# Vision tower on one core: weight jobs and softmax steps reordered in the first turns

**Profiler page.** How to read it: one execution, slowest core, us unless ns; L and a number is a source line. 1 busy time by engine, 2 the same in 40 slices (tenths; PEclk the granted TensorE clock), 3 DMA queues, 4 the chain that set the end, 5 groups by cost and what they waited for, 6 DMA issues and landing times.

```text
span 2924.4 us, 61984 instructions
## 1 busy us (share of the span) xinstructions
PE 2812.7 (96%) x16932; PEld 1398.0 (48%) x16932; DVE 2473.8 (85%) x8771; ACT 1918.3 (66%) x5982; POOL 1973.7 (67%) x1735
## 2 busy tenths in 40 slices
PE   6778799999999999999999999999999999999987
PEld 5665344444444444444444444444444444444433
DVE  8997788888888888888888888888888888888874
ACT  7887766666666666666666666666666666666662
POOL 4542677776677766777677776777767777777763
PEclk9999899999999999999999999999999999999999
DMA  7884677666666666666666666666666666666762
GB/s 232 232 214 140 139 152 144 150 148 153 149 143 150 145 155 148 147 149 147 155 146 149 148 147 151 148 150 149 146 154 144 149 149 148 148 151 147 143 132 65
DMA packets 1220851, 442.64 MB, mean 151 GB/s; under 512 B 1167120, under 2 KB 1175568, under 8 KB 1220640
## 3 DMA queue, kind: packets, MB, share of 16 engines
q1 hardware_dynamic: 1220640, 440.69, 67.2%
HBM read 88.22 MB, written 67.11 MB: 53 GB/s over the span
## 4 chain that ended last, share of the span: by engine, by line
PE 89%; DVE 4%; ACT 2%; issue 2%; DMA 1%; POOL 1%; SPq 0%; ACTq 0%; DVEq 0%; POOLq 0%
PE bank_b L1765 45%; PE bank_a L1765 22%; PE bank_c L1765 11%; PE score L1730 4%; PE pv L1754 3%; PE kps L565 2%; PE pv L1869 1%; DVE z L496 1%; ACT probs L1335 1%; DVE z L495 1%; PE pv L1825 0%; PE bank_c L1825 0%; DVE u L469 0%; POOL probs L1244 0%; DMA tok_h<-kout 0%
## 5 line engine op out<-in xcount | busy, mean ns | idle before, releaser
L1335 ACT ACTIVATE probs<-probs,negmax 128x128 f32<-128x128 f32 x2048 | 789.8, 387 | 238.1 <-DVE negmax L1487 238.0
L1248 POOL TENSOR_TENSOR p_hl<-probs,p_hl 128x512 f16<-128x512 f32 x512 | 613.9, 1199 | 342.4 <-ACT p_hl L1344 338.7
L1244 POOL TENSOR_TENSOR probs<-probs,rsum 128x512 f32<-128x512 f32 x512 | 556.5, 1087 | 219.2 <-DVE rsum L1498 219.2
L1765 PE MATMUL bank_a<-qkv_hi,xt 128*128 128x512 f16 x2048 | 652.3, 380 | 2.0 <-DMA xt<-xy_hl 2.0
L1765 PE MATMUL bank_b<-b_hi,yt 128*128 128x512 f16 x2016 | 630.8, 379 | 0.0
L1487 DVE CUSTOM_DVE_ANT_0 probs<-score,table,scal 128x128 f32<-128x128 f32 x2048 | 595.8, 347 | 34.8 <-issue 33.4
L1344 ACT ACTIVATE p_hl<-probs 128x512 f16<-128x512 f32 x512 | 319.8, 625 | 413.9 <-POOL probs L1244 413.9
L1541 DVE TENSOR_TENSOR heads<-rope_a,heads 128x512 f16<-128x512 f32 x320 | 409.1, 1294 | 30.0 <-ACT heads L1365 29.9
L1765 PE MATMUL bank_b<-o_hi,at_hi 128*128 128x512 f16 x1024 | 389.1, 380 | 1.5 <-ACT at_hi L1350 1.5
L1765 PE MATMUL bank_b<-o_lo,at_hi 128*128 128x512 f16 x1024 | 389.0, 380 | 0.0
L1765 PE MATMUL bank_a<-qkv_lo,xt 128*128 128x512 f16 x1024 | 388.9, 380 | 0.0
(11 more groups left out here) (219 smaller groups left out, 4533.0 us busy)
## 6 DMA issues: line engine op xcount, KB each, us to landing
hin<-tok_h SPq DMA_DIRECT2D x64, 512.0 KB, 3.3
r<-tok_h SPq DMA_DIRECT2D x64, 512.0 KB, 3.9
out_dram<-r SPq DMA_DIRECT2D x63, 512.0 KB, 2.9
tok_h<-kout SPq DMA_DIRECT2D x60, 512.0 KB, 6.1
probs_t<-p_hl SPq DMA_TRANSPOSE x512, 3.1
xc<-in_x_dram SPq DMA_DIRECT2D x32, 128.0 KB, 5.1
raw_a<-in_L_attn_wq_dram SPq DMA_DIRECT2D x4, 1024.0 KB, 10.2
raw_b<-in_L_attn_wo_dram SPq DMA_DIRECT2D x8, 512.0 KB, 4.5
```

The source lines that it names most:

```text
L1244: TT(x, x, rsum[:, u % 4].unsqueeze(2).to_broadcast([P, GR, T]), ALU.mult).then_inc(s_norm, 1)
L1248: TT(p_hl[:, u % 2, 1], probs[:, u % 4], p_hl[:, u % 2, 0], ALU.subtract).then_inc(s_plo, 1)
L1335: ins = A(probs[:, u % 4, g], probs[:, u % 4, g], ACT.Exp, bias=negmax[:, u % 4, g:g + 1], scale=-1.0, accum_out=sums[:, u % 4, g:g + 1])
L1765: ins = MM(bank, x(c), w[:, c, cols], start=(c == 0 and i == 0), stop=(c == KC - 1 and i == 2))
```

**Old kernel.**

| | us |
|---|---|
| median of 3 runs (2924.61 to 2926.28) | 2926.06 |
| profiled execution, its own time | 2926.02 |
| span of the profiled execution | 2924.4 |
| TensorE busy | 2812.7 (96%) |
| VectorE busy | 2473.8 (85%) |
| GpSimd busy | 1973.7 (67%) |
| ScalarE busy | 1918.3 (66%) |

**Computes.**

```python
h = _L0_tok_ref(log_dt, x, B, inv_A_real, A_imag, 1024)       # (64, 128, 1024)
h = h + _L0_attn_ref(_layernorm(h), wq, wk, wv, wo)
h = h + _L0_ffn_ref(_layernorm(h), W_base, b_base, lora_A, lora_B, router_W, router_b, domain_prior, active)

# attention: 32 query heads, 8 key heads of 32 channels, s = 128
q, k = rope(hidden @ wq.T), rope(hidden @ wk.T);  v = hidden @ wv.T
scores = einsum('bhqd,bhkd->bhqk', q, k) / sqrt(32)
attn = softmax(where(allowed, scores, NEG));  out = einsum('bhqk,bhkd->bhqd', attn, v) @ wo.T
# feed-forward
y = x @ W_base.T + b_base + sum over 4 active experts of alpha * (x @ A.T) @ B.T * 2
```

**Patch.** The ten output jobs ahead of the first scores become six; the other four and the 16 base jobs go into turn 0, in slots of 2, 2, 2, 3, 3, 3, 3 and 2 jobs behind the eight groups of scores, with other PSUM banks. The maximum of the base weight is reduced and spread one group later. In turns 0 and 1 VectorE takes the maxima of group u+1 before it inverts the sums of group u and writes low parts, and ScalarE takes the exponentials of group u before the high part of group u-1 or u-2. In the same turns the 24 matmuls of the second query projection are split as 3 ahead of the fourth group's scores, 9 behind them and 12 behind the fifth group's scores; before it was 15 ahead of the fourth group's scores and 9 behind them. Two jobs' conversions move from one list position to another ahead of these turns.

```diff
     MID = J_O + 6
+    LATE = MID + 6
+    per_slot = (2, 2, 2, 3, 3, 3, 3, 2)
+    SLOTS = [(LATE + sum(per_slot[:k]), LATE + sum(per_slot[:k + 1])) for k in range(8)]
...
-        return (j - MID) % 4 if j < J_B else 2 + (j - J_B) % 3
+        return (0, 1, 2, 3, 4, 2, 3, 2, 3, 2)[j - MID] if j < J_B else 2 + (j - J_B + 1) % 3
...
             if b == -1 and k == "last":
-                Prep.high(act, MID + 4, J_B)
+                Prep.high(act, MID + 4, LATE)
             if b == 0 and k != "norm" and k != "last":
-                Prep.high(act, J_B + 2 * k, J_B + 2 * k + 2)
+                Prep.high(act, *SLOTS[k])
...
                 if b == -1 and k == "last":
                     low(MID, MID + 4)
-                    dve.wait_ge(s_sums, NO)
-                    V.tensor_reduce(mx[:, 2:3], part_max[:, 0:NO], AX_X, ALU.max).then_inc(s_mx, 1)
-                    columns(2)
                 if b == -1 and k == "end":
-                    low(MID + 4, J_B)
-                if b == 0 and k == 0:
+                    low(MID + 4, LATE)
+                if b == 0 and k == 1:
                     powers(2)
...
                 if b == 0 and isinstance(k, int):
-                    low(J_B + 2 * k, J_B + 2 * k + 2)
+                    low(*SLOTS[k])
+                if b == 0 and k == 0:
+                    dve.wait_ge(s_sums, NO)
+                    V.tensor_reduce(mx[:, 2:3], part_max[:, 0:NO], AX_X, ALU.max).then_inc(s_mx, 1)
+                    columns(2)
...
-            Prep.turn(pe, MID, J_B)
+            Prep.turn(pe, MID, LATE)
...
+                ahead = isinstance(b, int) and b in (0, 1)
...
                 if attention:
+                    if ahead:
+                        exps(4)
                     probs_high(b, 3)
-                    exps(4)
+                    if not ahead:
+                        exps(4)
...
                 if attention:
+                    if ahead:
+                        maxima(5)
                     invert(b, 4)
                     early(4)
-                    maxima(5)
+                    if not ahead:
+                        maxima(5)
...
-                    if u == 0 and not some(b):
+                    if not some(b):
+                        prep.turn(pe, *prep.slots[u])
+                    if u == 1 and not some(b):
                         prep.spread(pe, 2)
-                    if not some(b):
-                        prep.turn(pe, prep.jb + 2 * u, prep.jb + 2 * u + 2)
...
-                if qkv:
-                    q(1, 0, 5)
+                spare = attention and not finish
+                if qkv:
+                    q(1, 0, 1 if spare else 5)
 
                 if attention:
                     scores(3)
                 if qkv:
-                    q(1, 5, 8)
+                    q(1, 1 if spare else 5, 4 if spare else 8)
...
                 if attention:
                     scores(4)
+                if qkv and spare:
+                    q(1, 4, 8)
```

More of the change, by code:

```diff
@@ L662, in prepare_weights @@
         done_a, done_c, done_score, done_pv = last_a + 1, last_c + 1, (last[0] + 1, last[1] + 1), last[4] + 1
-        jb, jend, mid = J_B, J_END, MID
+        jb, jend, mid, slots = J_B, J_END, MID, SLOTS
         @staticmethod
@@ L720, in act_open @@
             nc.scalar.activation(lbt, ps_b[:, :, :].rearrange("p a b -> p (a b)"), ACT.Copy).then_inc(s_lbt, 1)
-            Prep.high(act, 6, 14)
+            Prep.high(act, 6, 16)
             nc.scalar.activation(prs[:, :], prs[:, :], ACT.Ln).then_inc(s_pr, 1)
@@ L730, in act_after @@
         def act_after(act):
-            Prep.high(act, 14, MID)
+            Prep.high(act, 16, MID)
             act.wait_ge(s_scal[3], 1)
@@ L840, in begin @@
                 TS(prs[:, :], ps_p[:, 0], 1e-12, None, ALU.add).then_inc(s_pr, 1)
-                low(4, 10)
+                low(4, 12)
             def after():
-                low(10, J_O)
+                low(12, J_O)
                 dve.wait_ge(s_ps, 2)
@@ L1393, in turn @@
                 if attention:
+                    if ahead:
+                        exps(2)
                     probs_high(b, 0)
-                    exps(2)
+                    if not ahead:
+                        exps(2)
                 early(2)
@@ L1410, in turn @@
                 if attention:
+                    if ahead:
+                        exps(3)
                     probs_high(b, 2)
-                    exps(3)
+                    if not ahead:
+                        exps(3)
                 early(3)
@@ L1430, in turn @@
                 if attention:
+                    if ahead:
+                        exps(4)
                     probs_high(b, 3)
-                    exps(4)
+                    if not ahead:
+                        exps(4)
                 early(4)
                 if attention:
+                    if ahead:
+                        exps(5)
                     probs_high(b, 4)
-                    exps(5)
+                    if not ahead:
+                        exps(5)
                 early(5)
@@ L1445, in turn @@
                 if attention:
+                    if ahead:
+                        exps(6)
                     probs_high(b, 5)
-                    exps(6)
+                    if not ahead:
+                        exps(6)
                 early(6)
@@ L1452, in turn @@
                 if attention:
+                    if ahead:
+                        exps(7)
                     probs_high(b, 6)
-                    exps(7)
+                    if not ahead:
+                        exps(7)
                 early(7)
@@ L1593, in turn @@
                     heads_low(b, 3)
+                    if ahead:
+                        maxima(1)
                     early(0)
-                    maxima(1)
+                    if not ahead:
+                        maxima(1)
                 if qkv:
@@ L1603, in turn @@
                 if attention:
+                    if ahead:
+                        maxima(2)
                     invert(b, 0)
                     early(1)
-                    maxima(2)
+                    if not ahead:
+                        maxima(2)
                     invert(b, 1)
@@ L1620, in turn @@
                 if attention:
+                    if ahead:
+                        maxima(3)
                     invert(b, 2)
                     early(2)
-                    maxima(3)
+                    if not ahead:
+                        maxima(3)
                 if qkv:
@@ L1642, in turn @@
                 if attention:
+                    if ahead:
+                        maxima(4)
                     invert(b, 3)
                     early(3)
-                    maxima(4)
+                    if not ahead:
+                        maxima(4)
                 if qkv:
@@ L1679, in turn @@
                 if attention:
+                    if ahead:
+                        maxima(6)
                     invert(b, 5)
                     early(5)
-                    maxima(6)
+                    if not ahead:
+                        maxima(6)
                 if qkv:
@@ L1690, in turn @@
                 if attention:
+                    if ahead:
+                        maxima(7)
                     invert(b, 6)
                     early(6)
-                    maxima(7)
+                    if not ahead:
+                        maxima(7)
                     early(7)
```

**After the run.** The kernel now needs 0.67% more time.

The change makes the kernel slower: 2943.41 us median (2942.44 to 2945.64, 4 runs) against 2925.34 us (2923.08 to 2926.28, 4 runs) for the kernel before on the same chip. The ratio is 1.0067, 95% interval 1.0055 to 1.0079, or 18.1 us. The span of the profiled execution went from 2924.4 to 2940.8 us.

A forecast was written before the change was run, and what follows sets the result against it. TensorE, busy 96% of the span, was taken to bound the kernel. The terms -6.0 + 3.7 - 7 - 1 - 1 gave about -11 us, cut to -10 us for transposes: 2916 us, range 2905 to 2923 us.

The forecast's parts named there:

- the handing round: First attention turn: loop of maxima, exponentials, high part, low part; maxima before low parts saves 7 of TensorE's 12.1 us waiting.
- The first scores 6.0 us earlier: Ahead of the first scores: six output jobs instead of ten bring those scores about 6.0 us earlier.
- The four jobs back for 3.7 us, and room for them in the first attention turn: First attention turn: four returning output jobs cost TensorE 3.7 us; ScalarE and VectorE have room for their conversions.
- About 1 us less half-clock work: First attention turn: 1 us of TensorE's work at half clock goes, as moved products fill the holes.
- The second attention turn, 1 us to be won: Second attention turn: waits for maxima (2.4 us) and the turned input (2.0 us) lose perhaps 1 us together.
- The way to the other side: Slots of three jobs on three banks add 5 us waits, half clock 12 us more against 11 saved; 2932 us.
- 1 us taken off for transposes behind later base jobs: Transposes that now wait for later base jobs: 1 us taken off the gain, from about 11 to 10 us.
- What TensorE saves or loses early goes to the end: Whatever TensorE saves before its work becomes dense, from the third turn on, reaches the kernel's end nearly undiminished.

**Why the prediction was wrong.**

2916 us was forecast, with a 0.08 chance of slower; 2943.41 us was measured.

- **The main cause.** In the first attention turn VectorE was to take the next group's maxima before it writes the low parts of the weight jobs, and I said that this cuts the handing round open and frees 7 of TensorE's 12.1 us of waiting. This step failed. It ties the engines together instead. TensorE issues the next jobs right behind each group of scores, and each job needs a bank that only an earlier job's low part sets free; a low part behind the next maxima can't be written before TensorE has come to those scores, with the products of the projections in between (21 in each of the first two slots, 9 to 12 in the next three). While TensorE computes, VectorE stands at the maxima (15.3 us of waiting in front of maxima in this turn, 1.6 us before), and while VectorE takes the maxima and writes the low parts, TensorE stands with further products behind it. TensorE's waits for low parts in this turn grew from 12.1 to 21.0 us, and the turn from 40.5 to 60.4 us. Putting VectorE's old order back in that turn alone brought 2943.41 down to 2930.23 us; the new order alone, in an otherwise unchanged kernel, cost 9.9 us (2933.83 us); and moving only the low parts in front of the maxima again, with the inverted sums still behind, gave 2931.08 us. With the softmax ahead (VectorE's maxima and ScalarE's exponentials both taken earlier) in this turn alone, on top of the moved jobs and products, the time rose from 2.4 to 13.3 us above before, 10.8 of the 18.1 us.
- That a ready operation waits behind one that isn't ready is in line with the Trainium skill, "Perfetto Trace Analysis", section "Tensor Engine Instruction (MATMUL, LD_WEIGHTS)": "ACT/DVE/GPSIMD are strict FIFO." This trace agrees: low parts whose high parts were finished at 278.28 us began at 285.99 us, behind maxima that started at 283.69 us.
- **The first scores 6.0 us earlier.** Right: counted from the first job that closes the turn ahead, they came 5.7 us earlier (5.8 instead of 11.6 us). But 2.1 us of it came back at once: in all six kernels with only six jobs ahead, the second job of the turn's first slot waits 2.1 us for a low part, whichever order VectorE has, and the forecast put this at nothing.
- **The four jobs back for 3.7 us, and room for them in the first attention turn.** Wrong. With the jobs and products moved but no softmax ahead the kernel took 2926.40 us, no measurable difference (ratio 0.9998 to 1.0017). The four jobs took 5.0 us there, as one ran at half speed; the waits for low parts were 12.5 us, not fewer than before; and the 72 products of the turn took 18.6 us instead of 16.2, the slowest of them behind the fifth scores at a granted clock of 0.63. The 5.7 us won ahead of the turn came back as 7.8 us inside it (48.3 against 40.5 us). Whether slots of three jobs on three banks keep the waits there was not separated from the rest.
- **About 1 us less half-clock work.** Wrong in sign. With the same jobs and products TensorE was busy 39.3 us in the turn with the new softmax order and 35.6 us without it: 3.7 us more for the same instructions, at granted clocks of 0.82 and 0.89.
- **The second attention turn, 1 us to be won.** Wrong in sign. The waits for maxima (2.4 us) went, but the wait for the next turn's turned input rose from 2.0 to 6.8 us, and the turn took 38.1 instead of 36.6 us up to the first product behind that wait. The chain of waits passes there from ScalarE's exponentials over the high and low part of the probabilities to GpSimd's low part of the normalised rows and the transpose behind it. With the new order ScalarE takes the next exponentials ahead of the high part, and GpSimd stood 3.55 us for it, 1.95 us before. With the softmax ahead in the first of these two turns only, TensorE's wait was 2.0 us again and the time 2937.46 us, 4.8 us nearer to before. That size is uncertain: the intervals overlap, and by the profiled executions this turn was 2.0 us shorter and the whole from the first closing job on 0.4 us.
- **The way to the other side** was named as 2932 us: rounds that wait for all low parts, and half clock over the moved products. The symptom was right, the reason mostly not. The added waits come from VectorE's order and not from three jobs on three banks, as they appear with two jobs on three banks too; and with the products back in their old place the kernel still took 2940.54 us. A smaller share of the moved products in the half-clock work is not excluded, as the intervals of these two kernels overlap.
- **1 us taken off for transposes behind later base jobs.** No run shows this by itself.
- **What TensorE saves or loses early goes to the end.** Right, but with the other sign: of the 18.2 us that the span grew from the first closing job on, 15.8 had arisen by the first product of the third attention turn, and none was won back behind it.

In sum, by the medians: 10.8 us for the softmax ahead in the first attention turn, 4.8 us for the second, 2.4 us for the moved jobs and products, together the 18.1 us. The split between the two turns is as uncertain as the 4.8 us.

GpSimd's timeline after, in the second attention turn (start, us, instruction, idle before and its releaser), shows the wait of 3.55 us and the low part of the rows that follows it:

```profile
350.28 1.16 POOL L1252 TENSOR_TENSOR p_hl<-probs,p_hl 128x512 f16<-128x512 f32 x1 [3.55 <-ACT p_hl L1349]
...
354.29 2.12 POOL L1267 TENSOR_TENSOR xy_hl<-xyn,xy_hl 128x1024 f16<-128x1024 f32 x1
```

**What to carry to other kernels.**

Before an operation is moved ahead on an engine that works through its list in order, ask what the moved operation waits for and who waits for those it now stands in front of. If both are the same engine, as TensorE was here for maxima and for free banks, the two engines can end up taking turns, as here. Work that only frees a buffer (here 0.7 us a low part) belongs in front of work that needs a result still to come; and an engine that is idle for 12 us of a turn has room only if what it waits for gets shorter.

**What the runs showed that I had not expected.**

The same wait was not followed by the same clock. TensorE waited 2.0 us for the turned input of the third attention turn in the kernel before and in the one with jobs and products moved and no softmax ahead (2926.40 us); the granted clock of the stretches behind it was, before and then there:

```profile
346.33:351.00 4.67, 4.67 (x24) 2.19 (x25) 3.88 (x22) 3.22 (x14) 2.98 (x4) 1.00 0.57 118
```

```profile
344.69:349.50 4.81, 4.81 (x15) 1.86 (x16) 4.02 (x22) 3.22 (x14) 3.10 (x5) 0.65 0.53 111
```

15 instructions in 4.81 us against 24 in 4.67 us: a clock partly at 1.2 and partly at 2.4 GHz, worth about 2 us, decided by something other than that wait. In the 12.6 us ahead of the stretch TensorE was busy for the same 8.93 us at a granted clock of 1.00 in both. The kernel before with only VectorE's order changed (2933.83 us) ran at 1.00 there too, and the one with the softmax ahead in the first attention turn alone (2937.46 us) at 0.64, so the two with the products moved ran slow and the two without did not; with one profiled execution of each, this may be chance. The Trainium skill, "TensorE: Matmul & The Clock Gate", section "Part 1: The HAM clock gate (the "warmup" mystery)", says of the start of a kernel that how many matmuls run at the low clock varies from run to run. No run here shows this, as each kernel has one profiled execution; the run times show only a spread. The four runs of the changed kernel with the split of the products undone lay between 2934.35 and 2941.63 us, 7 us apart, where 22 runs of the kernel before stayed within 3 us.
